# Three pooling MLPs run as one unrolled stream of 32 tiles, with the keys read in place and no barriers between the stages

## What was changed

One function, `pools`, replaces three calls of `mlp` and one of `clear`. It runs 32 tiles in one block. The loops are unrolled in full: `unrolled` emits each step in turn, as the listing above has it. The staging buffer and both copies go, and the matmuls read `kp1`, `kp2` and `kp3` where they lie. Where a stage follows another, TensorE waits on the count of added pairs. The clearing is VectorE's first instruction in the block, and only the last tile's matmul waits for it. The fills are issued by SyncE in the same block.

```diff
--- before.py
+++ after.py
@@ -426,36 +426,32 @@
     return mm
 
 
-def mlp(m, tag, stage, src, dst, tiles, pairs, load=None):
-
-
-
-
+def pools(m, kp1, kp2, kp3, kcT, load):
+
+
+    counts = [TOK // 2 // P, TOK // 4 // P, NPT]
+    jobs = [(stage, i) for stage in range(3) for i in range(counts[stage])]
+    tiles, paired = len(jobs), counts[0] + counts[1]
+    tag = "p"
     with ExitStack() as c:
-        x = m.sb(c, tag + "x", [P, 3, HP, P])
         sq = m.sb(c, tag + "sq", [P, 3, NH, HD + 1])
         ss = m.sb(c, tag + "ss", [P, 3, NH])
         rstd = m.sb(c, tag + "rstd", [P, 3, NH])
         z = m.sb(c, tag + "z", [P, 3, HP, P])
-        g = m.sb(c, tag + "g", [P, 3, HP, P]) if pairs else None
+        g = m.sb(c, tag + "g", [P, 3, HP, P])
         y = m.psum(c, tag + "y", [P, 3, 2, 512])
         tp = m.psum(c, tag + "tp", [P, 2, 512])
-        x0_ok, x1_ok, mm_ok, sq_ok, ss_ok, eps_ok, rstd_ok, z_ok, tp0_ok, tp1_ok, g0_ok, g1_ok, pair_ok = m.sems(
-            c, tag, "x0_ok x1_ok mm_ok sq_ok ss_ok eps_ok rstd_ok z_ok tp0_ok tp1_ok g0_ok g1_ok pair_ok")
+        mm_ok, sq_ok, ss_ok, eps_ok, rstd_ok, z_ok, tp0_ok, tp1_ok, g0_ok, g1_ok, pair_ok, clear_ok = m.sems(
+            c, tag, "mm_ok sq_ok ss_ok eps_ok rstd_ok z_ok tp0_ok tp1_ok g0_ok g1_ok pair_ok clear_ok")
         tp_ok, g_ok = (tp0_ok, tp1_ok), (g0_ok, g1_ok)
         with m.nc.Block() as block:
-            if load is not None:
-                @block.sync
-                def _(sp):
-                    load(sp)
+            @block.sync
+            def _(sp):
+                load(sp)
 
             @block.vector
             def _(dve):
-                def stage_in(i, s):
-                    if later(i, 3):
-                        dve.wait_ge(mm_ok, 2 * i - 5)
-                        dve.sem_inc(m.passed, 1)
-                    dve.tensor_copy(x[:, s, 0:3], src[:, 0:3, bass.ds(i * P, P)]).then_inc(x0_ok, 1)
+                dve.memset(kp3[:, :, TPOOL:], 0.0).then_inc(clear_ok, 1)
 
                 def squares(i, s):
                     for a in range(2):
@@ -464,7 +460,7 @@
 
                 def scale(i, s):
                     dve.wait_ge(rstd_ok, i + 1)
-                    if later(i, 3):
+                    if i >= 3:
                         dve.wait_ge(tp_ok[1], i - 2)
                     for a in range(2):
                         dve.tensor_tensor(z[:, s, 3 * a:3 * a + 3].rearrange("p b (e d) -> p (b e) d", d=HD),
@@ -472,66 +468,68 @@
                                           rstd[:, s, 6 * a:6 * a + 6].unsqueeze(2).to_broadcast([P, 6, HD]),
                                           ALU.mult).then_inc(z_ok, 1)
 
-                def add_pairs(i, s):
-                    dve.wait_ge(g_ok[1], i + 1)
+                def add_pairs(t, s):
+                    stage, i = jobs[t]
+                    if stage == 2:
+                        return
+                    dve.wait_ge(g_ok[1], t + 1)
                     two = g[:, s].rearrange("p h (n k) -> p h n k", k=2)
-                    dve.tensor_tensor(dst[:, :, bass.ds(i * (P // 2), P // 2)], two[:, :, :, 0], two[:, :, :, 1],
+                    dve.tensor_tensor((kp2, kp3)[stage][:, :, i * (P // 2):(i + 1) * (P // 2)], two[:, :, :, 0], two[:, :, :, 1],
                                       ALU.add).then_inc(pair_ok, 1)
-                pipelined(dve, tiles, 3, (0, stage_in), (1, squares), (2, scale), *([(3, add_pairs)] if pairs else []))
-                if pairs:
-                    dve.wait_ge(pair_ok, tiles)
+                unrolled(tiles, 3, (1, squares), (2, scale), (3, add_pairs))
 
             @block.tensor
             def _(pe):
-                def dense(i, s):
+                def dense(t, s):
+                    stage, i = jobs[t]
+                    src = (kp1, kp2, kp3)[stage]
+                    if stage == 1:
+                        pe.wait_ge(pair_ok, 2 * i + 2)
+                    if stage == 2:
+                        pe.wait_ge(pair_ok, counts[0] + min(2 * i + 2, counts[1]))
+                    if t == tiles - 1:
+                        pe.wait_ge(clear_ok, 1)
                     for a in range(2):
-                        pe.wait_ge((x0_ok, x1_ok)[a], i + 1)
-                        if later(i, 3):
-                            pe.wait_ge(z_ok, 2 * i + a - 5)
+                        if t >= 3:
+                            pe.wait_ge(z_ok, 2 * t + a - 5)
                         pe.matmul(y[:, s, a, 0:384], m.ones3[:], m.mlp_b3[:, stage, :], start=True, stop=False)
                         for h in range(3):
-                            mm = pe.matmul(y[:, s, a, h * P:(h + 1) * P], x[:, s, 3 * a + h, :], m.mlp_w[:, stage, :],
+                            mm = pe.matmul(y[:, s, a, h * P:(h + 1) * P], src[:, 3 * a + h, i * P:(i + 1) * P], m.mlp_w[:, stage, :],
                                            start=False, stop=(h == 2))
                         mm.then_inc(mm_ok, 1)
 
                 def turn(i, s):
                     for a in range(2):
                         pe.wait_ge(z_ok, 2 * i + a + 1)
-                        if later(i, 1):
+                        if i >= 1:
                             pe.wait_ge(g_ok[a], i)
                         for h in range(3):
                             mm = pe.transpose(tp[:, a, h * P:(h + 1) * P], z[:, s, 3 * a + h, :], m.ident[:])
                         mm.then_inc(tp_ok[a], 1)
-                pipelined(pe, tiles, 3, (0, dense), (2, turn))
+                unrolled(tiles, 3, (0, dense), (2, turn))
 
             @block.scalar
             def _(act):
-                def stage_in(i, s):
-                    if later(i, 3):
-                        act.wait_ge(mm_ok, 2 * i - 4)
-                        act.sem_inc(m.passed, 1)
-                    act.activation(x[:, s, 3:6], src[:, 3:6, bass.ds(i * P, P)], ACT.Copy).then_inc(x1_ok, 1)
-
                 def square(i, s):
-                    if later(i, 3):
+                    if i >= 3:
                         act.wait_ge(ss_ok, 2 * i - 4)
                     for a in range(2):
                         act.wait_ge(mm_ok, 2 * i + a + 1)
                         act.activation(sq[:, s, 6 * a:6 * a + 6, 0:HD], y[:, s, a, 0:384].rearrange("p (h d) -> p h d", d=HD),
                                        ACT.Square).then_inc(sq_ok, 1)
 
-                def gelu(i, s):
+                def gelu(t, s):
+                    stage, i = jobs[t]
                     for a in range(2):
-                        act.wait_ge(tp_ok[a], i + 1)
-                        if pairs and later(i, 3):
-                            act.wait_ge(pair_ok, i - 2)
-                        act.sem_inc(m.passed, 1)
-                        to = g[:, s, 3 * a:3 * a + 3, :] if pairs else dst[:, 3 * a:3 * a + 3, bass.ds(i * P, P)]
+                        act.wait_ge(tp_ok[a], t + 1)
+                        if stage < 2 and t >= 3:
+                            act.wait_ge(pair_ok, t - 2)
+                        to = g[:, s, 3 * a:3 * a + 3, :] if stage < 2 else kcT[:, 3 * a:3 * a + 3, i * P:(i + 1) * P]
                         act.activation(to, tp[:, a, 0:384].rearrange("p (h n) -> p h n", n=P), ACT.Gelu,
                                        bias=m.mlp_be[:, stage:stage + 1],
                                        scale=m.mlp_g[:, stage:stage + 1]).then_inc(g_ok[a], 1)
                 act.wait_ge(eps_ok, 1)
-                pipelined(act, tiles, 3, (0, stage_in), (1, square), (3, gelu))
+                unrolled(tiles, 3, (1, square), (3, gelu))
                 act.wait_ge(g_ok[1], tiles)
 
             @block.gpsimd
@@ -540,10 +538,10 @@
 
                 def rsqrt(i, s):
                     pool.wait_ge(ss_ok, 2 * i + 2)
-                    if later(i, 3):
+                    if i >= 3:
                         pool.wait_ge(z_ok, 2 * i - 4)
                     pool.tensor_tensor(rstd[:, s], ss[:, s], m.half[:], ALU.pow).then_inc(rstd_ok, 1)
-                pipelined(pool, tiles, 3, (0, rsqrt))
+                unrolled(tiles, 3, (0, rsqrt))
 
 
 def pooled_state(m, kcT, xpT, wv, ksum):
@@ -2025,10 +2023,7 @@
                         kp1 = m.sb(k, "kp1", [P, HP, TOK // 2])
                         wk = m.sb(k, "wk", [DC, 2, A0])
                         keys(m, xT, wk, kp1)
-                        mlp(m, "p0", 0, kp1, kp2, TOK // 2 // P, True, lambda sp: fill(m, sp, 0, 30, 60))
-                        clear(m, kp3[:, :, TPOOL:])
-                        mlp(m, "p1", 1, kp2, kp3, TOK // 4 // P, True)
-                        mlp(m, "p2", 2, kp3, kcT, NPT, False)
+                        pools(m, kp1, kp2, kp3, kcT, lambda sp: fill(m, sp, 0, 30, 60))
                     wv = m.sb(c, "wv", [DC, 2, A0])
                     pooled_state(m, kcT, xpT, wv, ksum)
             big = m.sb(moe, "big", [P, NT * HP * P])
@@ -2092,16 +2087,6 @@
     sb = lambda name, shape, dt=F32: m.sb(c, name + str(layer), shape, dt)
```

(10 more changed lines are left out.)

## What the kernel has to compute

```python
def _mlp(x, W, b, g, be):
    return jax.nn.gelu(_ln(x @ W + b, g, be), approximate=False)

q = heads(x @ Wq); k = heads(x @ Wk); v = heads(x @ Wv)   # 32 x 12 heads x 144 tokens x 64
q = elu(q) + 1.0; k = elu(k) + 1.0
kc, vc = (k, v)
for i in range(3):
    kc = kc.reshape(b, H, -1, 2, D).mean(axis=3)           # neighbouring tokens in pairs
    kc = _mlp(kc, pool_W[i], pool_b[i], pool_g[i], pool_be[i])
    vc = vc.reshape(b, H, -1, 2, D).mean(axis=3)
kc = kc / math.sqrt(kc.shape[2])
kv = jnp.einsum('bhnd,bhne->bhde', kc, vc)
out = jnp.einsum('bhnd,bhde->bhne', q, kv) / (jnp.sum(q * kc.sum(axis=2, keepdims=True), axis=-1, keepdims=True) + 1e-06)
for i in reversed(range(3)):
    out = _mlp(out, exp_W[i], exp_b[i], exp_g[i], exp_be[i])
h = out.transpose(0, 2, 1, 3).reshape(b, n, H * D) @ Wo + bo
...
```

## Baseline

| | before |
|---|---|
| median of 3 runs | 3064.44 us (3063.74 to 3065.3) |
| profiled execution | 3064.61 us, span 3062.8 us |
| TensorE matmul busy | 2541.7 us (83%) |
| VectorE busy | 1745.5 us (57%) |
| ScalarE busy | 1119.4 us (37%) |
| GpSimd busy | 912.7 us (30%) |
| first SyncE issue of the first pooling stage | 177.54 us |
| first VectorE work of the second stage's clearing | 253.40 us |
| first issue of `pooled_state` | 317.27 us |

### Profiler output for the unedited kernel

One profiled execution on the slowest core, in us unless ns is written; L12 is line 12 of the kernel. 1 busy time (PEld: TensorE's weight loads), 2 busy tenths in 40 slices (PEclk: granted clock), 3 DMA queues, 4 the chain that ended last, 5 costly groups with the idle time before them and its releaser, 6 DMA issues. The chain is left out here.

```text
span 3062.8 us, 54181 instructions
## 1 busy us (share of the span) xinstructions
PE 2541.7 (83%) x14441; PEld 2012.6 (66%) x14442; DVE 1745.5 (57%) x4741; ACT 1119.4 (37%) x2283; POOL 912.7 (30%) x1109
## 2 busy tenths in 40 slices
PE   4996699958887887619999999985787766999996
PEld 2975599946776666507767676752676555777773
DVE  6785366635566666635555555549898653333335
ACT  2264233314444444313333333331675122333332
POOL 0043111133335555552222222220234561222220
PEclk6996799978888888759999999995898558999995
DMA  4973200059411111131111111115001311111104
GB/s 139 307 207 106 74 14 13 13 165 307 141 29 40 40 40 50 49 115 46 48 46 46 46 46 48 47 50 166 7 1 39 125 55 38 37 37 36 37 30 143
DMA packets 203196, 231.70 MB, mean 76 GB/s; under 512 B 18589, under 2 KB 186303, under 8 KB 202331
## 3 DMA queue, kind: packets, MB, share of 16 engines
q1 hardware_dynamic: 180540, 184.73, 20.9%
q0 software_dynamic: 21888, 44.97, 4.3%
q10 hardware_dynamic: 640, 0.39, 0.1%
HBM read 86.24 MB, written 143.36 MB: 75 GB/s over the span
## 5 line engine op out<-in xcount | busy, mean ns | idle before, releaser
L1369 PE MATMUL x0hps<-big,x0xT 96*128 (+1 forms) x1280 | 475.6, 493 | 0.0
L1340 POOL DMA_INDIRECT expert_out<-x0y,x0at x160 | 155.5, 972 | 492.8 <-issue 274.2
L1369 PEld LDWEIGHTS x0hps<-big,x0xT 96*128 96x128 f32 (+1 forms) x1280 | 218.8, 191 | 94.0 <-issue 2.0
L908 PE MATMUL d0y<-mlp_w,big 128*128 128x128 f32 x1296 | 240.3, 331 | 0.0
L1228 POOL TENSOR_TENSOR d0rs<-d0ss,half 128x12 f32<-128x12 f32 x72 | 164.6, 2285 | 239.3 <-DVE d0ss L1056 238.0
L1369 PE MATMUL x1hps<-w,x1xT 97*128 (+1 forms) x640 | 234.7, 489 | 0.0
L1064 DVE TENSOR_TENSOR d0z<-d0y,d0rs 128x768 f32<-128x768 f32 x108 | 103.4, 957 | 220.3 <-POOL d0rs L1228 219.1
L908 PEld LDWEIGHTS d0y<-mlp_w,big 128*128 128x128 f32 x1296 | 193.1, 224 | 44.6 <-issue 44.6
L1443 DVE TENSOR_SCALAR region<-x0hps 128x384 f32<-128x384 f32 x160 | 89.2, 557 | 202.5 <-PE x0hps L1369 202.5
L993 ACT ACTIVATE d0sq<-d0y 128x384 f32<-128x384 f32 x216 | 106.2, 492 | 241.0 <-PE d0y L908 238.4
L1389 PEld LDWEIGHTS x0yps<-w,big 128*128 128x128 f32 x960 | 164.4, 189 | 44.2 <-issue 1.8
(11 more groups left out here) (405 smaller groups left out, 5423.5 us busy)
## 6 DMA issues: line engine op xcount, KB each, us to landing
slot_rows<-empty SPq DMA_DIRECT2D x111, 772.0 KB, 10.3
x0xin<-slot_rows SPq DMA_DIRECT2D x160, 96.5 KB, 1.9
w<-in_w SPq DMA_DIRECT2D x3, 4608.0 KB, 13.6
ga0g<-expert_out SPq DMA_DIRECT2D x36, 384.0 KB, 3.6
big<-in_w SPq DMA_DIRECT2D x16, 576.0 KB, 4.3
x1xin<-slot_rows SPq DMA_DIRECT2D x80, 96.5 KB, 1.9
ga1g<-expert_out SPq DMA_DIRECT2D x36, 192.0 KB, 3.0
h<-h_in SPq DMA_DIRECT2D x1, 3456.0 KB, 9.6
```

What stands on the lines that cost most here:

```text
L908: mm = pe.matmul(y[:, q % 2, a, k * P:(k + 1) * P], src(i, 3 * a + k), m.mlp_w[:, mlps[n], :], start=False, stop=(k == 2))
L1340: pool.indirect_dma_start(out=m.ys, out_offset=bass.IndirectOffsetOnAxis(ap=at[:, s:s + 1], axis=0), in_=y[:, s % 2, :], in_offset=None).t ...
L1369: mm = pe.matmul(hps[:, s, half, 0:HW], xT[0:r, s, k, :], w1[0:r, e, k, half * HW:(half + 1) * HW], start=(k == 0), stop=(k == 1))
```

## On the chip

New time over old: 0.9881, so faster.

| | before | after |
|---|---|---|
| median | 3064.09 us (4 runs) | 3028.39 us (4 runs) |
| ratio, 95% interval | 1 | 0.9881 (0.9862 to 0.9900) |
| profiled execution | 3064.61 us, span 3062.8 us | 3024.96 us, span 3023.1 us |
| first fill to the load of `pooled_state` | 317.27 - 177.54 = 139.7 us | 282.41 - 178.64 = 103.8 us |

The kernel is faster by 35.7 us. One of the four executions after took 7041.24 us; the median counts it, the ratio leaves it out, and without it the median is 3027.5 us. The stretch from the first fill to the next stage's load, which I call the stretch from here on, is 36.0 us shorter, so the gain lies in it. The wider gap between the two spans (39.7 us) includes 4.8 us that came after the stretch in this one pair of executions, and the medians don't show them.

What follows compares the result with a forecast made beforehand. TensorE and VectorE bound steady flow; between stages nothing flows. Stream end 178.2 + 61.0 + 40.3 - 0.5 = 279.0 us against 317.27, 38 us less: 3064.4 - 38 = 3026 us, range 3018 to 3036 us.

Steps and rivals of the forecast that it cites:

- The wait for the fills: End of the first stage's block: 14.2 us without work were read as waiting for SyncE's fills, which would leave the path.
- The two joints: Between pooling stages: two extra pipeline fills and drains would be gained, with no separate size given.
- The copies: Each tile: VectorE falls from six to five operations of about 0.55 us, yet the tile stays near 2.9 us.
- Who sets the tile: First pooling stage in steady flow: TensorE and VectorE together hold the tile, at 2.88 us.
- the stream's end: End of the pooling stream: near 279.0 us, from the first stage's 61.0 us plus fourteen tiles at 2.88 us.
- the first copy: Start of the pooling stream: the missing first copy takes off about 0.5 us.
- The forecast's way to be slower: Three-slot rings lock the engines in turn; at 4.2 us a tile, about 3069 us; chance of slower 0.01.

## Looking back

### Why the prediction was right, and where its sum was 2.5 us off

- **The main cause.** The kernel took 3028.39 us against 3064.09 us, 35.7 us less; 3026 us had been forecast. The gain is the time in which the three pooling stages did not flow. Before, each stage drained, passed a barrier and filled again, and the first stage also stood still until SyncE had got rid of its fills. The stretch from the first fill to the next stage's load fell from 139.7 to 103.8 us, 36.0 us.
- **The wait for the fills: 12 us, right.** The forecast read VectorE's 14.17 us of idle time before the clearing as the block's end waiting for SyncE. With the fills split 22 and 8 over the first two blocks, and nothing else changed, that idle time was 0.65 us and the stretch 127.6 us, 12.1 us less. The kernel took 3049.99 us against 3060.86 us (ratio 0.9970, 0.9958 to 0.9981).
- **The two joints: 23 us, right.** That the second and third stages also fill and drain their own pipelines was part of the forecast. From the kernel with the fills split, which has copies and barriers, to the single stream with copies (stretch 104.95 us) there are 22.7 us. Part of it is the time between the last half tile (one bias matmul and three fp32 matmuls) of one stage and the first of the next: 10.5 and 9.3 us with the barriers, where the flow has at most 1.8 us. The rest is the slow start behind each joint, with half tiles of 2.00 us at a granted clock of 0.50 where at 1.00 they take about 1.13 us. TensorE had run out of work (busy for 1.75 us of the 4 us from 232 to 236 us in the kernel before), the clock had fallen from 1.00 to 0.50 (from 2.4 to 1.2 GHz), and the next stage began slowly. The Trainium skill, page "TensorE: Matmul & The Clock Gate", section "HAM oscillation", describes this pattern for waits on DMA between bursts of matmuls: each next burst starts cold. The trace agrees: the granted clock was 0.50 from the second stage's first matmul at 254.91 us until about 269.6 us before the change, and it is 1.00 in that place in the stream.
- **The copies: about 1 us, right.** The forecast said that a tile stays near 2.9 us, as TensorE keeps its matmuls (14 of them, in 20 records). It went from 2.92 to 2.91 us, though VectorE's busy time in 30 us fell from 29.69 to 24.59 us. With the copies put back into the stream the kernel took 3025.03 us, the same ratio of 0.9881, and the stretch was 1.2 us longer. Taking the copies from the three separate blocks and unrolling their loops changed nothing either: 3063.39 us, ratio 1.0006 (0.9996 to 1.0017). The three shares, 12.1 + 22.7 + 1.2 = 36.0 us, are steps between four traces and add up by construction. The share of the joints is the least sure of them: in the stream the first stage ran 2.9 us longer at the low clock than in the kernel with the fills split, so with the same clock it would be near 25.6 us.
- **Who sets the tile.** Before, TensorE and VectorE both looked full, and the busy shares couldn't say which one held the other. TensorE did: with two bias matmuls taken from each tile of the stream, 0.26 us each from start to the next matmul's start, and no work less for any other engine, a tile went to 2.41 us and the kernel to 3006.62 us (ratio 0.9823, where the changed kernel has 0.9881). VectorE, at 29.73 us of 30, is then the fullest.
- **The step that was off: the stream's end, by 2.5 us.** The sum carried the first stage's 61.0 us over and added 14 tiles at 2.88 us, which put the end 100.8 us after TensorE's first work. It came at 281.98 - 178.69 = 103.3 us. The first bias matmul of the 18th tile, before and after:

```profile
229.76 0.33 PE L491 MATMUL p0y<-mlp_b,ones 3*128 3x384 bf16 x1
...
232.94 0.33 PE L495 MATMUL py<-mlp_b,ones 3*128 3x384 bf16 x1
```

It comes 229.76 - 178.21 = 51.55 us after TensorE's first work before the change and 232.94 - 178.69 = 54.25 us after it in the stream, 2.7 us later. Before, the clock had risen about 6 us after the start; in the profiled run of the changed kernel it took 13.6 us, and the half tiles in between went at 2.0 us. So the term that was mis-sized is the warm-up inside the first stage. The other errors are small and nearly cancel: a tile of 2.91 instead of 2.88 us makes 0.5 us, the first copy, taken off though it lies ahead of the first matmul, 0.5 us, and the stream's end is 1.2 us shorter than the first stage's was.

- **The forecast's way to be slower did not happen.** The three-slot rings might have locked the engines in turn without the copies' slack, at 4.2 us a tile. In the stream a tile takes 2.91 us, and TensorE is busy for all 30 us of the windows from 200 to 230 and from 230 to 260 us.

### What to carry to other kernels

Look between the stages before you look inside them: the work in each tile did not get faster here, and all but 1 us came from the two joints and from one wait for another engine. Background transfers in a block with a barrier at its end belong there only up to the time that the block's computing takes; moving 8 of 30 fills on by one block took 12 us off the stretch and 11 us off the kernel's median. Where two engines both look full, take work from one and see whether the tile follows: VectorE lost 5 us in 30 and nothing moved, TensorE lost 0.52 us a tile and nearly all of it came back as time. The first cut was still not useless: VectorE stood at 2.89 us a tile with its copy, by estimate, and without the room that the cut made TensorE's gain would have ended there.

### What the runs showed of the hardware

**The clock rose at two different times.** In each run the granted clock is 0.50 or falls to it when the first stage begins, and TensorE is busy from its first matmul on. The windows of the changed kernel (length, then TensorE, weight loads, VectorE, ScalarE, GpSimd, granted clock, DMA share, GB/s):

```profile
184.00:186.00 2.00, 2.00 (x9) 1.45 (x9) 0.56 (x1) 0.49 (x1) 2.00 (x1) 0.50 1.06 308
...
190.00:192.00 2.00, 2.00 (x11) 1.67 (x10) 0.66 (x2) 1.17 (x2) 0.26 (x2) 0.50 1.10 308
192.00:194.00 2.00, 2.00 (x13) 1.38 (x13) 0.94 (x3) 1.99 (x4) 2.00 (x1) 0.91 1.10 307
```

And of the kernel before:

```profile
182.00:184.00 2.00, 2.00 (x9) 1.45 (x7) 1.02 (x2) 0.90 (x2) 0.51 (x1) 0.50 1.04 312
184.00:186.00 2.00, 2.00 (x13) 1.29 (x12) 0.56 (x1) 1.01 (x3) 1.80 (x1) 0.92 1.08 315
```

The clock rose near 184 us in the kernel before, with the fills split, and without the bias, and between 192 and 195 us in the changed kernel, in the one with copies, and in the three blocks without copies. Kernels with and without copies, and blocks and streams, are on both sides, so no part of the change sorts them. The Trainium skill, page "TensorE: Matmul & The Clock Gate", section "What's actually happening", says that how many matmuls run cold at a start varies from run to run. Each kernel has only one trace here, so no run shows that, and whether these 8 us are chance or belong to a kernel stays open. Their price can be read from the 18th tile's first bias matmul: it comes 51.5 us after the stage's first matmul in the kernel before and with the fills split, and 54.3 to 54.9 us after it in the three late ones, 2.7 to 3.4 us more. The late rise is the usual one here: behind the joints, in the second and third stages of the three kernels with barriers, the clock stayed at 0.50 for 10 to 15 us behind the first matmul, with TensorE at work.

**SyncE issues large transfers about as fast as they move, and a block's end waits for the issue.** From the first issue to the end of the last, the 30 fills of 772 KB took 75.29 us before, 75.13 us after and 74.42 us in the blocks without copies, 2.5 us for each, at 300 to 310 GB/s and a DMA share near 1.10 while TensorE worked. It is not a fixed cost of an issue: with the fills split over two blocks, the first 3 issues behind the pause took 2.46 us together. A fill lands well after its issue: 10.3 us from issue to landing, as the median of the 111 fills in the kernel before. The windows around the block's end there, with the columns as above:

```profile
252.00:254.00 2.00, 0.00 (x0) 0.00 (x0) 0.38 (x1) 0.00 (x0) 0.00 (x0) 0.50 1.01 305
254.00:256.00 2.00, 1.09 (x4) 0.77 (x5) 1.01 (x2) 0.94 (x2) 0.16 (x1) 0.50 0.99 298
```

The last issue ended at 252.83 us and the next block's clearing came at 253.40 us, while 298 GB/s still moved from 254 to 256 us. So the block's end waited for SyncE's issues and not for the data to land.
